# Filling four scatter tables beside the first projection of a graph network: who issues the fills, and when each table is used

**Profiler page.** The page is one execution under the profiler, slowest core; times in us unless marked ns, Lnnn a source line. Parts: engine busy times, 40 slices in busy tenths (PEclk is TensorE's granted clock), DMA queues, the critical chain, the costliest instruction groups (busy, mean ns, idle before and its releaser), DMA issues.

```text
span 3132.6 us, 33934 instructions
## 1 busy us (share of the span) xinstructions
PE 2359.4 (75%) x8673; PEld 1193.5 (38%) x8673; DVE 1666.7 (53%) x5002; ACT 1166.6 (37%) x2011; POOL 2035.5 (65%) x1575
## 2 busy tenths in 40 slices
PE   0367888888888887777775005888988888888999
PEld 0134444444444444343332002444444444444444
DVE  2034555555555555555553785555555555555566
ACT  0024444444444444444443232222222222222455
POOL 0037778878878888888887204777777777777200
PEclk6688999999999999998898557999999999999999
DMA  9959999999999999999999997777777777777565
GB/s 320 389 105 133 143 147 145 144 146 150 148 144 148 141 139 138 140 142 137 140 137 138 384 374 225 232 232 230 228 228 230 226 225 228 230 230 232 178 203 190
DMA packets 281759, 612.28 MB, mean 195 GB/s; under 512 B 34161, under 2 KB 34290, under 8 KB 281558
## 3 DMA queue, kind: packets, MB, share of 16 engines
q0 software_dynamic: 175616, 411.14, 71.3%
q1 hardware_dynamic: 57558, 105.02, 9.8%
q10 hardware_dynamic: 48384, 93.86, 8.2%
HBM read 326.25 MB, written 296.49 MB: 199 GB/s over the span
## 4 chain that ended last, share of the span: by engine, by line
DMA 44%; POOL 20%; PE 13%; issue 10%; DVE 5%; ACT 1%; SPq 0%; POOLq 0%; DVEq 0%; ACTq 0%
DMA acc<-room 41%; POOL room L445 15%; PE bank L1026 5%; POOL acc L404 5%; PE bank L971 4%; DVE room L790 3%; DMA room<-x_dram,idx_all 2%; PE bank L965 2%; DVE stats L771 1%; PE bank L993 1%; PE bank L1017 1%; SPq L365 0%; DMA room<-acc 0%; ACT room L518 0%; ACT room L567 0%
## 5 line engine op out<-in xcount | busy, mean ns | idle before, releaser
L404 POOL DMA_INDIRECT acc<-room x784 | 1238.8, 1580 | 479.2 <-ACT room L518 235.0
L445 POOL DMA_INDIRECT room<-x_dram,idx_all x784 | 774.8, 988 | 402.7 <-issue 228.8
L917 PE MATMUL bank<-room 128*128 128x512 f32 x1568 | 835.1, 654 | 38.0 <-ACT room L518 37.1
L518 ACT ACTIVATE room<-bank 128x512 f32<-128x512 f32 x784 | 467.2, 596 | 791.1 <-DMA acc<-room 750.9
L971 PE MATMUL bank<-room,sel 128*128 128x512 f32 x1176 | 557.6, 610 | 1.1 <-DMA room<-x_dram,idx_all 0.8
L746 DVE SCALAR_TENSOR_TENSOR room<-agg,in_hi,room 128x512 f32<-128x512 f32 x196 | 147.7, 754 | 740.4 <-ACT room L506 736.2
L909 PE MATMUL bank<-room 128*128 128x128 f32 x1568 | 242.6, 303 | 273.5 <-issue 267.5
L917 PEld LDWEIGHTS bank<-room 128*128 128x128 f32 x1568 | 286.6, 207 | 277.2 <-issue 150.4
L584 ACT CAST high<-room 128x512 fp32r<-128x512 f32 x196 | 121.1, 618 | 689.2 <-DMA room<-x_dram,idx_all 656.9
L909 PEld LDWEIGHTS bank<-room 128*128 128x128 f32 x1568 | 214.2, 209 | 414.3 <-issue 414.1
L723 DVE TENSOR_SCALAR room<-bank,room 128x128 f32<-128x128 f32 x784 | 266.9, 403 | 117.4 <-PE bank L898 117.4
(11 more groups left out here) (101 smaller groups left out, 2441.0 us busy)
## 6 DMA issues: line engine op xcount, KB each, us to landing
room<-acc SPq DMA_DIRECT2D x196, 256.0 KB, 4.9
acc<-agg ACTq DMA_DIRECT2D x3, 12800.0 KB, 69.2
room<-x_dram SPq DMA_DIRECT2D x98, 256.0 KB, 3.0
acc<-in_x ACTq DMA_DIRECT2D x1, 12544.0 KB, 52.3
acc<-room POOLq DMA_INDIRECT x784, 5.8
x_dram<-room ACTq DMA_DIRECT2D x49, 256.0 KB, 5.2
room<-x_dram,idx_all POOLq DMA_INDIRECT x784, 3.8
own_dram<-room ACTq DMA_DIRECT2D x49, 256.0 KB, 3.9
```

The source lines that it names most:

```text
L404: nc.gpsimd.indirect_dma_start(acc_tensors[acc_of(k)], bass.IndirectOffsetOnAxis(to_all[:, k:k + 1].bitcast(U32), axis=0), msg[:, k % MSG, ...
L445: nc.gpsimd.indirect_dma_start(gathered[:, slot, :], None, x1_dram, bass.IndirectOffsetOnAxis(idx_all[:, k:k + 1].bitcast(U32), axis=0),). ...
L518: nc.scalar.activation(msg[:, k % MSG, :], psum_msg[k % GROUP][:], ACT.Copy).then_inc(msg_ready, 1)
L917: nc.tensor.matmul(psum_msg[c][:], mix[:, q, c * P:(c + 1) * P], win[:, q, :], start=True, stop=True).then_inc(msg_summed, 1)
```

**Starting point.**

| what | value |
|---|---|
| time, median of 3 runs | 3135.45 us (3132.17 to 3142.81) |
| the profiled execution's own time | 3134.46 us |
| its span | 3132.6 us |
| GpSimd busy | 2035.5 us (65%), 1238.8 of it in the 784 scatters |
| TensorE busy | 2359.4 us (75%) |
| chain that ended last, share of `DMA acc<-room` | 41% |
| DMA busy share, 40 to 60 us / 60 to 140 us / 140 to 160 us | 0.85 / 1.03 to 1.04 / 1.05 |
| DMA busy share, 160 to 180 us / 180 to 200 us | 0.57 / 0.45 |
| DMA busy share, 500 to 1000 us | 1.03, with 257 scatters |
| TensorE blocks of support, 128 to 145 us | 3.67 us each (8 matmuls) |

**Reference program.**

```python
def _layernorm(x, axis=-1, eps=1e-05): ...   # (x - mean) / sqrt(var + eps)

def gnn0(x, weight, bias, src, dst, w):
    support = x @ weight                                   # [6250, 512]
    msgs = w[:, None] * support[dst]                       # gathered by dst (sorted)
    return segment_sum(msgs, src, 6250) + bias             # scattered by src (random)

def gnn1(h, src, dst, W_self, W_neigh, b):
    agg = segment_sum(h[src], dst, 6250)
    deg = segment_sum(ones(len(src)), dst, 6250)
    return relu(h @ W_self.T + agg / max(deg, 1)[:, None] @ W_neigh.T + b)

x = _layernorm(x + gnn0(x, W0, b0, src, dst, w))
x = _layernorm(x + gnn1(x, src, dst, W_self, W_neigh, b1))
# 6250 nodes, width 512, 100000 edges, dst sorted, all float32
```

**Modification.** SP, which already issued the edge loads and the support input blocks, now loads the bias row as well, and it issues the fills of tables 1, 2 and 3 after the round trip of the group bases and after the input blocks 6 to 11. ScalarE keeps the fill of table 0, its last 128 rows first. The tables come into use one after another: one table for chunks 0 to 5, two from chunk 6, three from chunk 20, four from chunk 36; before it was one for chunks 0 to 7, two from chunk 8, four from chunk 24. The first six support blocks go to six different PSUM banks, so TensorE waits for their eviction only before its first `mix_group`.

```diff
--- before.py
+++ after.py
@@ -19,7 +19,7 @@
 SEL = 2
 MSG = 8
 ACCS = 4
-FIRST = (8, 24)
+FIRST = (6, 20, 36)
 SPLIT = 1
 EPS = 1e-5
 NO_ROW = 1000.0
@@ -44,7 +44,7 @@
     GE = GROUP * CHUNK
     assert BLOCKS % 2 == 1 and BLOCKS >= 5 and GROUPS % RING == 0 and GROUPS % 2 == 0
     assert rows < 2 ** 13 and ROUNDS == BLOCKS and BLOCKS > 40
-    assert EARLY + GROUPS // EVERY >= BLOCKS
+    assert EARLY + GROUPS // EVERY >= BLOCKS and EARLY <= 6 and len(FIRST) == ACCS - 1
 
     x1_dram = nc.dram_tensor("x1_dram", [rows, D], F32).ap()
     own_dram = nc.dram_tensor("own_dram", [rows, D], F32).ap()
@@ -195,6 +195,10 @@
         psum_mix = banks[GROUP:GROUP + SEL]
         psum_src = banks[6]
         psum_sup = banks[7]
+        def psum_of(s):
+
+            return banks[s] if s < EARLY else psum_sup
+
         psum_sum = banks[0:SEL]
         psum_deg = banks[SEL:2 * SEL]
         psum_t, psum_xt = banks[4:6]
@@ -303,11 +307,8 @@
 
         def acc_of(k):
 
-            if k < FIRST[0]:
-                return 0
-            if k < FIRST[1]:
-                return k % 2
-            return k % ACCS
+            known = 1 + sum(k >= first for first in FIRST)
+            return k % known
 
         def acc_before(k):
 
@@ -333,6 +334,7 @@
             sp.dma_start(dn_i, dst_n.rearrange("(p t) e -> p t e", p=HALF)).then_inc(dstn_in, 16)
             for t, a in ((dst_i, dst_t), (idx_all[:], src_t), (wgt, w_t)):
                 sp.dma_start(t, a).then_inc(edges_in, 16)
+            sp.dma_start(b0_rows, b0.rearrange("(o n) -> o n", o=1).broadcast_to([P, D])).then_inc(b0_in, 16)
             sp.dma_start(bias_in, b1.rearrange("(o n) -> o n", o=1).broadcast_to([2, D])).then_inc(bias_arrived, 16)
             sp.wait_ge(groups_known, 1)
             sp.dma_start(base_dram.rearrange("(p t) -> p t", p=HALF), g_base[:]).then_inc(base_out, 16)
@@ -341,7 +343,19 @@
             sp.dma_start(base_i, base_dram.rearrange("(o g) -> o g", o=1).broadcast_to([P, GROUPS])).then_inc(base_in, 16)
             sp.dma_start(wide_row, wide_dram.rearrange("(o g) -> o g", o=1)).then_inc(base_in, 16)
 
-            for s in range(XT, BLOCKS):
+            def load_xt(s):
+                sp.wait_ge(sup_done, s - XT + 1)
+                sp.dma_start(xt_in_t[:, s % XT, :, :], xt[:, s, :, :]).then_inc(xt_in[s % XT], 16)
+
+            for s in range(XT, 2 * XT):
+                load_xt(s)
+            sp.wait_ge(b0_in, 16)
+            sp.dma_start(acc_tensors[1].rearrange("(b p) d -> p b d", p=P),
+                         b0_rows.rearrange("p (o d) -> p o d", o=1).broadcast_to([P, BLOCKS + 1, D])).then_inc(acc_ready[1], 16)
+            for k in range(2, ACCS):
+                sp.dma_start(acc_tensors[k].rearrange("(b p) d -> p b d", p=P),
+                             zeros.rearrange("p (o d) -> p o d", o=1).broadcast_to([P, BLOCKS + 1, D])).then_inc(acc_ready[k], 16)
+            for s in range(2 * XT, BLOCKS):
                 sp.wait_ge(sup_done, s - XT + 1)
                 sp.dma_start(xt_in_t[:, s % XT, :, :], xt[:, s, :, :]).then_inc(xt_in[s % XT], 16)
 
@@ -472,17 +486,10 @@
             act.dma_start(w_a[:], w0.rearrange("(k p) n -> p k n", p=P)).then_inc(w0_in, 16)
             for s in range(2, XT):
                 load_xt(s)
+            act.wait_ge(zeros_ready, 1)
+            act.dma_start(acc_tensors[0][rows:rows + P, :], zeros).then_inc(acc_ready[0], 16)
             act.dma_start(acc_tensors[0][0:rows, :].rearrange("(b p) d -> p b d", p=P),
                           x.rearrange("(b p) d -> p b d", p=P)).then_inc(acc_ready[0], 16)
-            act.dma_start(b0_rows, b0.rearrange("(o n) -> o n", o=1).broadcast_to([P, D])).then_inc(b0_in, 16)
-            act.wait_ge(zeros_ready, 1)
-            act.dma_start(acc_tensors[0][rows:rows + P, :], zeros).then_inc(acc_ready[0], 16)
-            act.wait_ge(b0_in, 16)
-            act.dma_start(acc_tensors[1].rearrange("(b p) d -> p b d", p=P),
-                          b0_rows.rearrange("p (o d) -> p o d", o=1).broadcast_to([P, BLOCKS + 1, D])).then_inc(acc_ready[1], 16)
-            for k in range(2, ACCS):
-                act.dma_start(acc_tensors[k].rearrange("(b p) d -> p b d", p=P),
-                              zeros.rearrange("p (o d) -> p o d", o=1).broadcast_to([P, BLOCKS + 1, D])).then_inc(acc_ready[k], 16)
 
             def sup_evict(s):
                 act.wait_ge(sup_done, s + 1)
@@ -490,7 +497,7 @@
                     act.wait_ge(flag_ready, 1)
                     for k in range(1, ACCS):
                         act.wait_ge(acc_ready[k], 16)
-                nc.scalar.activation(sup[:, s, :], psum_sup[:], ACT.Copy).then_inc(sup_out, 1)
+                nc.scalar.activation(sup[:, s, :], psum_of(s)[:], ACT.Copy).then_inc(sup_out, 1)
 
             for s in range(EARLY):
                 sup_evict(s)
@@ -877,10 +884,10 @@
 
             def support(s):
                 pe.wait_ge(xt_in[s % XT], 16 * (s // XT + 1))
-                if s >= 1:
+                if s > EARLY:
                     pe.wait_ge(sup_out, s)
                 for k in range(KT):
-                    last = nc.tensor.matmul(psum_sup[:], xt_in_t[:, s % XT, k, :], w_a[:, k, :], start=k == 0, stop=k == KT - 1)
+                    last = nc.tensor.matmul(psum_of(s)[:], xt_in_t[:, s % XT, k, :], w_a[:, k, :], start=k == 0, stop=k == KT - 1)
                 last.then_inc(sup_done, 1)
 
             for s in range(EARLY):
@@ -918,6 +925,7 @@
 
             with pe.If(wide == 0):
                 spread(0)
+                pe.wait_ge(sup_out, EARLY)
                 mix_group(0)
                 spread(1)
                 for G in range(GROUPS):
```

**Outcome.** The edit saved 1.7% of the run time.

| | before | after |
|---|---|---|
| time, median of 4 runs | 3138.22 us (3132.17 to 3142.81) | 3083.05 us (3081.72 to 3083.66) |
| ratio, 95% interval | | 0.9825 (0.9806 to 0.9844) |
| span of the profiled execution | 3132.6 us | 3079.9 us |
| last scatter landed, memset of `agg` begins | 1723.4 us | 1670.5 us |
| from there to the end | 1409.2 us | 1409.4 us |

By the medians the kernel is 55.2 us faster; the 95% interval of the ratio makes this 49 to 61 us, and the two profiled executions differ by 52.7 us. The first fence is the page of after, in 40 slices of 77 us; the second slice now has scatters in it.

What follows compares the result with a forecast made beforehand. It took ScalarE, held by issuing fills, to delay the first scatters, with fills keeping the DMA engines full until about 165 us; chunk 36 comes 48 us earlier, so 3135 - 48 = 3087 us, 8 times in 10 between 3062 and 3108 us.

Steps and rivals of the forecast that it cites:

- ScalarE is held by issuing: First stage: the last two fills keep ScalarE until 120.56 us, TensorE stands still 104.75 us, first scatter only at 158.46 us.
- Six blocks are done near 44 us, table 0 lands near 75 us: Start of the first stage: six support blocks at some 5 us each; sharing with table 1 doubles table 0's remaining 17 us.
- A scatter under the fills takes 9.5 us, chunk 6 near 132 us: First stage: six scatters on one table at 9.5 us each during fills, against 5.5 us for lone ones, end near 132 us.
- The fills, pushed back by the scatters' traffic, end near 190 us: First stage: fills end near 190 us, about twelve more scatters go by then at 4.8 us, chunk 20 starts near 198 us.
- Sixteen more at 1.9 us bring chunk 36 to about 228 us, and from there the pace is the same: After the fills: chunk 36 near 228 us instead of 275.75; both kernels then scatter equally fast, so the 48 us stay.
- the support products would not wait for the input blocks: Support input blocks from 12 on stand behind SP's fills; block 12 is needed only after chunk 72, later than the fills' end.
- The slower end: Scatters and fills hinder each other: 35 us a scatter, fills until 330 us, about 3155 us; chance of slower 0.03.

**Why the prediction was right, and which of its steps was mis-sized.**

The forecast was 3087 us with a range from 3062 to 3108, and 3083.05 us was measured. The main cause of the gain, 55 us by the medians and 52.7 us in the profiles, is that ScalarE was held from 5.6 to 120.6 us by issuing the fills and the bias row between them, and with it the whole chain behind its evictions; with SP as the issuer the first scatter starts at 77.5 us instead of 158.5. With the fills moved alone, one PSUM bank and the old opening of the tables, the kernel took 3087.9 us (ratio 0.9843). That is 45.8 us under the 3133.7 us of the kernel before beside it, where the whole change is 50.7 us under it. With the fills left to ScalarE but issued behind its six early evictions, the kernel took 3115.2 us.

- "ScalarE is held by issuing." Right for most of the hold. Between two issues, from 49.3 to 59.0 us, it waited for the bias row, which landed 52.7 us after its issue at 6.26 us:

```profile
45.23 4.07 ACTq L479 DMA_DIRECT2D acc<-agg  x1
59.02 0.38 ACTq L481 DMA_DIRECT2D acc<-agg  x1
```

  And it is the engine, hardly the place in the order: with the fills issued behind the six evictions ScalarE still stood for 87.1 us, and the first scatter went at 133.0 us. The Trainium skill, "DMA: Bandwidth & Descriptors", section "Issuing engines are not separate DMA queues", says that issuing on several engines saves only the initiating engine's time, which it calls usually small beside the transfer. Here that time was 61.1 us for two fills of 12.8 MB each on ScalarE, which landed 69.2 and 81.1 us after their issue, and 85.6 us on SP. So the first half of the sentence fits the traces, and the second does not hold for this case.
- "Six blocks are done near 44 us, table 0 lands near 75 us." The blocks took 3.43 us each rather than 5 and were done near 37 us; table 0 landed at 76.5 us (5.97 + 70.5). Sharing was the greater part of its delay: with table 1 held back until table 0 had landed, table 0 took 56.7 us and landed near 62 us, against 52.3 us in the kernel before.
- "A scatter under the fills takes 9.5 us, chunk 6 near 132 us." It took 8.9 to 9.9 us, and chunk 6 started at 133.3 us; after the fills a pair into two tables takes 5.6 us again. The size was read from one overlap in the trace of before. The Trainium skill, "DMA: Bandwidth & Descriptors", section "Queues, rings and completion order", says that each DMA engine takes turns between the queues that it has work for. The tail of table 0 fits this (at 36.8 us it had 21.5 us left by the landing time of before, and took 39.7 beside table 1), and so do scatters that take 8.9 to 9.9 us beside a fill and 5.5 us without one; no run shows the turns themselves.
- "The fills, pushed back by the scatters' traffic, end near 190 us", which was reckoned as 25 us later than before. This step was mis-sized. By the traffic of the window from 160 to 180 us the fills ended near 164 us before and near 174 after; by the landing of the last fill, at 167.8 and 175.1 us. That is 7 to 10 us for 14 scatters more, and 4 us in which the DMA engines had stood idle before (share 0.85 from 40 to 60 us, 1.05 after) were used as well: by this estimate 0.8 to 1 us a scatter, and not the 1.9 us that one takes in the steady stage. Chunk 20 started at 189.5 us and not 198.
- "Sixteen more at 1.9 us bring chunk 36 to about 228 us, and from there the pace is the same." These sixteen took 34.5 us, 2.2 us each and not 1.9, so 4 us of the 8.5 us by which chunk 20 came early were lost again: that chunk 36, at 224.0 us, came within 4 us of the forecast is in part luck. The lead of 51.7 us there was 52.9 us at the end of the stage. So close an agreement is in part luck too, as in the six experiments the lead changed by up to 8.3 us over the same stretch. The rest of the kernel took 1409.2 us before and 1409.4 after. It was expected that the support products would not wait for the input blocks that now stand behind the fills, and the page of after shows no such wait (count, then busy us and mean ns, then idle before and its releaser):

```profile
L890 PE MATMUL bank<-w_a,room 128*128 128x512 f32 x392 | 180.1, 605 | 12.8 <-DMA w_a<-in_w 12.8
```

- The parts beside the fills were not priced one by one. The opening order is worth 7.1 us where the banks are new (3090.1 us without it; chunk 36 comes 10.7 us earlier with it), as two scatters fewer go alone under the fills. With one bank the difference is 3.3 us (3087.9 against 3084.6), inside the spread of the runs, though chunk 36 comes 7.2 us earlier there. The six banks are worth nothing measurable now (3084.6 us without them). With ScalarE still issuing, banks and order together gave 15.8 us, since six blocks then wait ready when ScalarE comes free, and one bank made them follow at 4.45 us each. The 15.8 and the 45.8 us of the fills add to 61.6, against 50.7 for the whole change under the same kernel before, so they overlap by some 11 us; at chunk 36 it is 12 us (18.7 + 44.9 against 51.7).
- The slower end, scatters of 35 us under fills that crawl to 330 us, did not come: the longest step on one table in the changed kernel was 10.6 us.

Not settled is how the DMA engines divide their time: in the kernel before their share reads 1.03 to 1.04 while fills run at 385 GB/s, and 1.03 while the scatters, with no fill beside them, run at 147 GB/s. No run varied this by itself.

**What to carry to other kernels.**

Before a large DMA is put on an engine's queue, look at how long that engine stands in the issue: the trace shows it as the length of the issue itself. For an engine that other work waits on, much of it can be lost time: here a hold of 115 us cost some 50 us of the kernel, as the fills themselves had to run in either case. Give such fills to an engine with nothing to do, and fix first what holds the chain: the banks gained nothing once ScalarE was free. When a gain is an earlier start under contention, carry it forward to the point where both kernels run at the same pace; a start 14 us earlier was worth nothing there, where the contention lasted 14 us longer.

**What the runs showed of the hardware.**

- An issue of a 256 KB load took ScalarE 38.9 us in the kernel before (6.26 us into the run), right behind the 12.5 MB fill of table 0 on the same queue. On SP's queue, with no fill ahead of it, the same load was issued in 1.02 us in the changed kernel. The fill's own issue, with only small loads ahead of it, took 0.67 us:

```profile
5.55 0.67 ACTq L475 DMA_DIRECT2D acc<-in_x  x1
...
6.26 38.94 ACTq L477 DMA_DIRECT2D agg<-in_b  x1
```

- The fill of table 1 shows the same: issued near 36.7 us it took SP 0.43 us, with no fill ahead on its queue, and ScalarE 16.55 us, where table 0 was still under way on the same queue.
- A busy share of the DMA engines of 1.0 is not a full load. From 60 to 140 us the fills moved 372 to 407 GB/s at 1.03 to 1.06 in the two kernels, and 14 scatters more on top of them cost them, by the estimate above, 0.8 to 1 us each; a share of 1.03 stood beside 147 GB/s when scatters ran without fills.
- The early blocks of the changed kernel followed one another every 3.43 us, with the granted clock at 1.00 from 15 to 40 us, the 2.4 GHz level. In the kernel before TensorE stood still for 105 us, and the granted clock was 0.50, the 1.2 GHz level. The first block after that took 5.27 us, in a stretch (122 to 128 us) with a mean clock of 0.68, and each of the next four took 3.67 us at 1.00.
